# Expert up products as one float32 product each, one W1 copy per block, and a reordered opening: an image block with attention, retrieval attention and a sorted mixture of experts on eight NeuronCores

## The chip, the cores and the metric

The kernel runs on the 8 NeuronCores of one Trainium2 chip. The batch of 16 images is split into two per core; the weights are the same for all, and no core waits for another by the program. The metric is the device time of one execution in microseconds, which is that of the slowest core. Line numbers are those of the kernel before.

## The reference, cut to what matters

Each image is a map of 128 channels by 32 x 32 = 1024 positions. Three layers follow one another.

```python
x = x + conv_attention(group_norm(x))      # 4 heads of 32, relative position logits
t = tokens(x)                              # 1024 tokens of 128
t = t + retrieval_attention(layer_norm(t)) # 8 searches x 2 retrievals, heads of 16
xf = layer_norm(t)
probs = softmax((xf @ Wr) / 2.5); top2 = the two best of 8 experts, weights renormed
for e in range(8):
    h = gelu(xf @ W1[e] + b1[e])           # 128 -> 512, "up"
    out = out + w[:, e] * (h @ W2[e] + b2[e])   # 512 -> 128, "down"
```

Everything is float32. The kernel computes only the two chosen experts of a token: it sorts tokens by expert into slots.

## The kernel before, in words

**Operands.** Many products are made with the type fp32r, a float32 read at reduced precision. To keep accuracy such an operand is split in two, `hi` (rounded) and `lo` (the rest), and a product is the sum of hi*hi, hi*lo and lo*hi. For attention the parts are stacked as rows of one operand (`q_main`, `k_main`, `q_rest`, `k_rest`): SP copies them there with DMAs of 32 rows (`rows_to`, L1738). The keys' operands also hold a one-hot table of the positions (`onehot`), 64 rows for 4 heads, 1 MB, once in `k_main` (rows from 32) and once in `k_rest` (rows from 64); with the relative logits `rw` and `rh` in the queries' operand it adds the position term (`onehot_to`, L1732 to L1734).

**Opening.** `BEFORE` (L110) is the list of pieces that every engine runs through, each with its own part: the group norm of image 0, weights, one-hot table, q, k, relative terms, v, then the group norm of image 1. After it TensorE makes the 32 score products of the first half of image 0 (`max_scores`, L626), from which VectorE takes row maxima (L1420), one at a time. The maxima are turned (L635), rounded by ScalarE (L1103) and sent by SP as a row of `q_main` (`max_to`, L1783). Only then the exponentials' products (`scores`, L649 with `q_main` and L650 with `q_rest`) can begin. TensorE waits for `onehot_in` and for `main1_in` of the head before a head's first product (L620 to L623), and for the maxima and `rest1_in` before the first step.

**Train.** Six groups (`TRAIN`) of 16 steps each follow, one group per image for the first layer and two per image for the second. In a step TensorE makes 4 heads' scores, ScalarE their exponentials into one of three buffers of `probs`, TensorE the products with the values; GpSimd adds pairs of buffers (`add_pair`, L996) for the denominators. ScalarE may refill a buffer only after the sum or the product that reads it. Other work is strewn between the steps by `PLAN`. Piece (5, 6) holds `split_w1` on VectorE (L1624 to L1627: all of W1, 8 x 512 columns, rounded, then subtracted) and, for GpSimd, `scatter1`, which is four of the 16 indirect DMAs of image 0 (L1035) that write tokens to their slots in DRAM.

**Experts.** An image has 23 blocks of 128 slots, each of one expert; so 46 blocks run one after another, image 0 first. Slots come back from DRAM in two loads per image (`load`, L1857), are turned four blocks at a time (`turn_slots`, L827) and split into `xt_hi` (ScalarE, L1127) and `xt_lo` (VectorE, L1321). For block v, W1 of its expert is copied to a fixed place, `w_hi` by ScalarE (L1170) and `w_lo` by VectorE (L1639), four blocks ahead (`W_AHEAD`); TensorE makes 4 x 3 products (`up`, L842 to L844), ScalarE the four gelus (L1281), TensorE 4 products with W2 (`down`, L865), which is plain float32. TensorE's order is up(v), down(v-1). `TAIL` strews the rest between the blocks: attention output, norm, turning, routing and sorting of image 1 in the blocks 1 to 9, its 16 scatters from block 9 on. A pair of scatters waits for `down_done` 13, 14, ... (FIRST_SCATTER). Block 23 is the first of image 1; ahead of it TensorE waits until all 16 scatters have landed and the slots are loaded. Behind block 45 come the store of the last chunk, 16 indirect gathers by GpSimd (L1047), the weighted sum, turning and the output.

**Order.** All orders are written out by hand; each engine goes through its own list in order, and semaphores tie them together. `scratch`, `expo` and `outputs` are rings of PSUM banks: use n waits until use n-3 (or n-2) has been drained.

Of the kernel before, what the change touches and what calls it, by code (L numbers as in the profile page):

```python
# [102 lines left out]
def landed_maxima(this):  # L103
# [6 lines left out]
BEFORE = (("norm", 0), ("weights", 0), ("onehot", 0), ("q", 0), ("k", 0), ("rw_by", 0), ("rh_by", 0), ("rw", 0), ("rh", 0),  # L110
          ("v", 0), ("norm", 1))
# [32 lines left out]
    (5, 6): [("compare1.0", 1), ("compare1.1", 1), ("split_w1", 0), ("share1.0", 1), ("scatter1", 0)],  # L144
# [31 lines left out]
W_AHEAD = 4  # L176
# [102 lines left out]
def build(nc, x, w_qk, w_v, rel_h, rel_w, wq_s, wk_s, wv_r, wq_r, wk_ret, w_out, wr, w1, b1, w2, b2, sorted_x, sorted_y, out):  # L279
# [4 lines left out]
    with ctx:  # L284
# [50 lines left out]
        w1_hi = new("w1_hi", [P, EXPERTS, FF], F32R, at=at_stack[0][0])  # L335
        w1_raw = new("w1_raw", [P, EXPERTS, FF], at=at_stack[0][1])
        w1_lo = new("w1_lo", [P, EXPERTS, FF], F32R, at=at_stack[0][1])
# [100 lines left out]
        w_hi, w_lo = ([new(f"{name}{n}", [P, FF], F32R, at=k_main1 + (W_AHEAD * m + n) * HALF_TILE) for n in range(W_AHEAD)]  # L438
                      for m, name in enumerate(("w_hi", "w_lo")))
        xt_hi, xt_lo = ([new(f"{name}{n}", [P, CHUNK * P], F32R, at=q_rest1 + (2 * m + n) * HALF_TILE) for n in range(2)]  # L440
                        for m, name in enumerate(("xt_hi", "xt_lo")))
# [26 lines left out]
        onehot_made, onehot_in = sem("onehot_made"), sems("onehot_in", IMAGES)  # L468
# [15 lines left out]
        w1_split, linked, out_done = sem("w1_split"), sem("linked"), sem("out_done")  # L484
# [6 lines left out]
        w_hi_copied, w_lo_copied = sem("w_hi_copied"), sem("w_lo_copied")  # L491
# [30 lines left out]
        def _(pe):  # L522
# [38 lines left out]
            def norm(im):  # L561

                pe.wait_ge(made, 5)
                for n in range(2):
                    bank = fill(f"gn{im}{n}")
                    pe.wait_ge(gn_ready[im], n + 1)
                    done(f"gn{im}{n}", pe.matmul(bank[:, 0:1], gn_avg[:], (gn_mv[:, 0:1], gn_var[:])[n], start=True, stop=True))
# [38 lines left out]
            def max_scores(this, n):  # L606
# [223 lines left out]
            def up(v):  # L830
# [8 lines left out]
                hi, lo = xt_hi[c % 2][:, at], xt_lo[c % 2][:, at]  # L839
# [38 lines left out]
            mine = {"norm": norm, "weights": turn_weights, "constants": constants, "rv": rv_piece, "route": route, "rank": rank,  # L878
# [25 lines left out]
            pe.wait_ge(w1_split, 1)  # L904
# [158 lines left out]
        def _(act):  # L1063
# [96 lines left out]
            def copy_w_hi(n):  # L1160

                im, b = divmod(n, BLOCKS)
                if b == 0:
                    act.wait_ge(numbers_ready[im], 1)
                if n == 0:
                    act.wait_ge(w1_split, 1)
                if n >= W_AHEAD:
                    act.wait_ge(*expo.full(f"up{n - W_AHEAD}"))
# [98 lines left out]
            for v in range(IMAGES * BLOCKS):  # L1267
# [6 lines left out]
                if v == 0:  # L1274
                    round_slots(0, 0)
# [628 lines left out]
```

## Time and profile before

| what | value |
|---|---|
| median of 3 runs | 765.86 us (761.28 to 838.01) |
| the profiled execution | 765.6 us |
| its span on the slowest core (core 6) | 763.6 us |
| spans of the eight cores | 748.9 to 763.6 us |
| mean granted TensorE clock, core 6 | 0.884 of full speed |
| instructions on core 6 | 12368 |
| TensorE busy | 661.9 us |

The span runs from the first to the last instruction of a core; about 2 us lie around it. The granted clock is TensorE's, where 1.00 is 2.4 GHz and 0.50 is 1.2 GHz. A row of the timeline merges instructions that follow one another; `x8` counts records. A plain float32 product leaves two records for matmul and two for weight load, an fp32r product one of each. `PEld` is the weight load, which runs beside the products ahead of it. Idle time in square brackets is that of the engine ahead of the row, with what ended it.

### The profile page before, as it was taken

How to read it: one execution, taken by the hardware profiler on the slowest of the kernel's cores; microseconds unless marked ns; L12 is line 12 of the kernel's file. 1: busy time of each engine (PE TensorE's matmuls, PEld its weight loads, DVE VectorE, ACT ScalarE, POOL GpSimd, SP SyncE). 2: the span in 40 equal slices, each digit the busy share in tenths (PEclk: the TensorE clock that was granted, in tenths of full speed). 3: DMA queues.
4: the chain of work that ended last, by engine and by line, in shares of the span. 5: the costliest groups of instructions: out<-in, count | busy, mean ns of one | idle time of the engine just before them, and what ended most of it. 6: DMA issues, size and time to landing. Idle time of an engine off the chain costs nothing.

```text
span 763.6 us, 12368 instructions; the slowest of 8 cores (748.9 to 763.6 us)
## 1 busy us (share of the span) xinstructions
PE 661.9 (87%) x4283; PEld 371.0 (49%) x4283; DVE 421.1 (55%) x903; ACT 356.2 (47%) x745; POOL 353.9 (46%) x378
## 2 busy tenths in 40 slices
PE   3597999999899997999999999988887998899931
PEld 2444555555444342433333433332234998799930
DVE  4584655755347769365776686696142655123233
ACT  2302554354443554455557453355344675347710
POOL 8600444455552556455575575368770005204334
PEclk9856999999999999699999996689597998669985
DMA  4993436050040220044002050000012001312222
GB/s 95 200 213 78 96 92 91 1 159 1 1 76 8 50 37 1 0 67 129 2 1 40 16 142 1 1 4 22 4 47 61 2 30 63 87 39 57 57 73 62
DMA packets 33590, 42.11 MB, mean 55 GB/s; under 512 B 6122, under 2 KB 24474, under 8 KB 33530
## 3 DMA queue, kind: packets, MB, share of 16 engines
q1 hardware_dynamic: 30458, 36.75, 21.9%
q0 software_dynamic: 3072, 4.58, 2.2%
q8 instruction: 35, 0.57, 0.3%
q14 instruction: 25, 0.20, 0.1%
HBM read 11.00 MB, written 9.18 MB: 26 GB/s over the span
## 4 chain that ended last, share of the span: by engine, by line
PE 66%; DVE 11%; POOL 9%; issue 6%; ACT 3%; DMA 3%; SPq 1%; another core or an unknown queue 1%; DVEq 0%; ACTq 0%; POOLq 0%
PE pv_ps L661 10%; PE ps L618 7%; DVE part_max L1420 6%; PE den_ps L675 5%; PE pe L649 4%; POOL probs L996 4%; PE pe L647 4%; PE ps L626 4%; PE ps L542 4%; PE pv_ps L865 3%; PE pe L650 3%; PE pe L844 3%; PE pe L843 3%; PE pe L842 2%; PE den_ps L865 2%
## 5 line engine op out<-in xcount | busy, mean ns | idle before, releaser
L996 POOL TENSOR_TENSOR probs<-probs 128x512 f32<-128x512 f32 x188 | 235.3, 1285 | 240.9 <-PE pv_ps L661 238.9
L1420 DVE TENSOR_REDUCE part_max<-ps 128x1 f32<-128x512 f32 x384 | 246.1, 685 | 119.2 <-PE ps L618 63.2
L1077 ACT ACTIVATE probs<-pe 128x512 f32<-128x512 f32 x384 | 212.0, 596 | 209.8 <-PE pe L647 101.0
L661 PE MATMUL pv_ps<-probs,v 128*32 128x512 f32 x768 | 110.9, 651 | 3.2 <-ACT pv_sb L1211 3.1
L1281 ACT ACTIVATE probs<-pe,bias 128x128 f32<-128x128 f32 x184 | 52.7, 370 | 51.7 <-PE pe L844 47.6
L1035 POOL DMA_INDIRECT sorted_x<-tn,slot_at x32 | 37.9, 1185 | 77.4 <-PE den_ps L865 59.2
L626 PE MATMUL ps<-k_main,q_main 96*128 96x512 f32 x128 | 58.2, 523 | 8.0 <-issue 7.9
L675 PE MATMUL den_ps<-probs,ones_col 128*32 128x512 f32 x392 | 58.0, 667 | 4.6 <-POOL probs L996 4.6
L649 PE MATMUL pe<-q_main,k_main 97*128 97x512 f32 x128 | 56.6, 442 | 5.9 <-issue 3.7
L1047 POOL DMA_INDIRECT y_tok<-sorted_y,slot_at x32 | 30.3, 948 | 65.2 <-PE pv_ps L865 36.6
L618 PE MATMUL ps<-k_rest,q_rest 48*128 48x512 f32 x128 | 50.8, 513 | 9.7 <-DVE part_max L1420 6.6
L842 PE MATMUL pe<-xt_hi,w_hi 128*128 128x128 f32 x184 | 55.2, 300 | 2.6 <-DVE w_lo L1639 2.6
L844 PE MATMUL pe<-xt_hi,w_lo 128*128 128x128 f32 x184 | 53.4, 290 | 0.0
L843 PE MATMUL pe<-xt_lo,w_hi 128*128 128x128 f32 x184 | 53.2, 289 | 0.0
L650 PE MATMUL pe<-q_rest,k_rest 128*128 128x512 f32 x128 | 52.1, 407 | 0.0
L626 PEld LDWEIGHTS ps<-k_main,q_main 96*128 96x128 f32 x128 | 27.2, 218 | 42.8 <-issue 29.6
L618 PE MATMUL ps<-k_main,q_main 48*128 48x512 f32 x128 | 45.7, 470 | 1.8 <-DVE part_max L1420 1.5
L618 PEld LDWEIGHTS ps<-k_rest,q_rest 48*128 48x128 f32 x128 | 21.4, 205 | 49.1 <-issue 26.1
L647 PE MATMUL pe<-q_rest,k_rest 49*128 49x512 f32 x128 | 41.4, 508 | 3.0 <-ACT probs L1077 2.8
L647 PE MATMUL pe<-q_main,k_main 49*128 49x512 f32 x128 | 40.5, 480 | 0.8 <-ACT probs L1077 0.8
L842 PEld LDWEIGHTS pe<-xt_hi,w_hi 128*128 128x128 f32 x184 | 38.1, 207 | 3.6 <-issue 3.6
L1639 DVE CAST w_lo<-w_lo 128x512 fp32r x46 | 19.4, 425 | 36.2 <-PE pe L844 21.5
(247 smaller groups left out, 888.9 us busy)
## 6 DMA issues: line engine op xcount, KB each, us to landing
sorted_x<-gn_avg SPq DMA_DIRECT2D x2, 1472.0 KB, 9.4
sorted_y<-y_sb SPq DMA_DIRECT2D x10, 256.0 KB, 2.4
k_main<-onehot SPq DMA_DIRECT2D x2, 1024.0 KB, 8.3
k_rest<-onehot SPq DMA_DIRECT2D x2, 1024.0 KB, 13.0
w_raw<-in_L_ffn_W SPq DMA_DIRECT2D x1, 2048.0 KB, 8.7
x_slots<-sorted_x SPq DMA_DIRECT2D x2, 768.0 KB, 5.9
x_slots<-sorted_x SPq DMA_DIRECT2D x2, 704.0 KB, 7.8
x<-in_x SPq DMA_DIRECT2D x2, 512.0 KB, 4.9
```

The lines of the kernel that those rows point to most:

```text
L618: done(name, pe.matmul(bank, qs[rows, pair, xb * P:(xb + 1) * P], ks[rows, pair, cols(yh)], start=True, stop=True))
L626: done(name, pe.matmul(bank, qs[0:ROW_MAX, h, xb * P:(xb + 1) * P], ks[0:ROW_MAX, h, cols(yh)], start=True, stop=True))
L647: ins = pe.matmul(bank, ks[rows, h // 2, keys], qs[rows, h // 2, cols(xh)], start=True, stop=True)
L649: pe.matmul(bank, ks[0:ROW_MAX + 1, h, keys], qs[0:ROW_MAX + 1, h, cols(xh)], start=True, stop=False)
L661: ins = pe.matmul(pv_ps[h * 32:(h + 1) * 32, :], v, probs[:, prob_buffer(t * STEPS + n), h, :], start=(yb == 0), stop=(yb == BLK - 1))
L675: ins = pe.matmul(den_ps[h * 32:(h + 1) * 32, :], ones_col[:], data[:, h, :], start=first, stop=last)
L842: pe.matmul(bank[:, rows], w_hi[v % W_AHEAD][:, rows], hi, start=True, stop=False)
L843: pe.matmul(bank[:, rows], w_hi[v % W_AHEAD][:, rows], lo, start=False, stop=False)
L844: ins = pe.matmul(bank[:, rows], w_lo[v % W_AHEAD][:, rows], hi, start=False, stop=True)
L996: pool.tensor_tensor(total[:, h, :], total[:, h, :], probs[:, prob_buffer(G), h, :], ALU.add).then_inc(summed, 1)
L1077: nc.scalar.activation(out_, expo.bank(name), func, **more).then_inc(expo.read(name)[0], 1)
L1420: drained(name, v.tensor_reduce(part_max[:, block, yh:yh + 1], full(name), AX_X, ALU.max))
```

## The change

- The `up` products become plain float32: one product per 128 columns in place of three. W1 is no longer split (`split_w1` goes), and x is no longer split: ScalarE copies the turned slots once (`turned_slots`), VectorE no longer takes part.
- There is one W1 copy per block, by VectorE (`copy_w1`); ScalarE's is gone. The places of `w_hi` and `w_lo` become eight places, filled eight blocks ahead.
- In the opening the one-hot rows of image 0 for `k_rest` are sent behind all other rows of image 0; those of image 1 are sent behind the first row of maxima. The semaphore is split into one for `k_main` and one for `k_rest`; the step's first product waits for the latter.
- The main relative rows of a head (`rw_hi`, `rh_hi`) are sent side by side, so SP waits for both at first.
- `norm` is split in four pieces (`stats`, `mean`, `variance`, `apply`), and those of image 1 are strewn through `BEFORE`; `apply` of image 1 waits until TensorE has made v of image 0.

```diff
-BEFORE = (("norm", 0), ("weights", 0), ("onehot", 0), ("q", 0), ("k", 0), ("rw_by", 0), ("rh_by", 0), ("rw", 0), ("rh", 0),
-          ("v", 0), ("norm", 1))
+BEFORE = (("stats", 0), ("mean", 0), ("variance", 0), ("apply", 0), ("weights", 0), ("onehot", 0), ("stats", 1), ("q", 0),
+          ("mean", 1), ("k", 0), ("variance", 1), ("rw_by", 0), ("rh_by", 0), ("rw", 0), ("rh", 0), ("v", 0), ("apply", 1))
...
-    (5, 6): [("compare1.0", 1), ("compare1.1", 1), ("split_w1", 0), ("share1.0", 1), ("scatter1", 0)],
+    (5, 6): [("compare1.0", 1), ("compare1.1", 1), ("share1.0", 1), ("scatter1", 0)],
...
-W_AHEAD = 4
+W_AHEAD = 8
...
                         if h == 0:
-                            pe.wait_ge(onehot_in[im], 32)
+                            pe.wait_ge(onehot_main_in[im], 16)
...
                     pe.wait_ge(rest1_in[TRAIN[t][0]], REST1)
+                    pe.wait_ge(onehot_rest_in[TRAIN[t][0]], 16)
...
-                pe.wait_ge(w_hi_copied, v + 1)
-                pe.wait_ge(w_lo_copied, v + 1)
+                pe.wait_ge(w1_copied, v + 1)
...
-                    pe.matmul(bank[:, rows], w_hi[v % W_AHEAD][:, rows], hi, start=True, stop=False)
-                    pe.matmul(bank[:, rows], w_hi[v % W_AHEAD][:, rows], lo, start=False, stop=False)
-                    ins = pe.matmul(bank[:, rows], w_lo[v % W_AHEAD][:, rows], hi, start=False, stop=True)
+                    ins = pe.matmul(bank[:, rows], w1_of[v % W_AHEAD][:, rows], xt[c % 2][:, at], start=True, stop=True)
...
-            def round_slots(im, c):
+            def turned_slots(im, c):
...
-                round_part(f"xt{im}_{c}", xt_hi[c % 2][:, 0:n], 0, src=scratch.bank(f"xt{im}_{c}0")[:, 0:n])
+                act.wait_ge(*scratch.full(f"xt{im}_{c}0"))
+                nc.scalar.activation(xt[c % 2][:, 0:n], scratch.bank(f"xt{im}_{c}0")[:, 0:n],
+                                     ACT.Copy).then_inc(scratch.read(f"xt{im}_{c}0")[0], 1)
...
-                for ahead in range(W_AHEAD) if v == 0 else (W_AHEAD - 1,):
-                    if v + ahead < IMAGES * BLOCKS:
-                        copy_w_hi(v + ahead)
...
+            def apply(im):
+                if im > 0:
+                    for k in range(2):
+                        dve.wait_ge(*scratch.full(f"v{im - 1}{k}"))
...
-            def split_w1(_):
-                dve.wait_ge(w1_in, 16)
-                link(v.tensor_copy(w1_hi[:], w1_raw[:]))
-                v.tensor_tensor(w1_lo[:], w1_raw[:], w1_hi[:].bitcast(F32), ALU.subtract).then_inc(w1_split, 1)
...
-                v.tensor_copy(w_lo[n % W_AHEAD][:], w1_lo[:, bass.ds(expert, 1), :].rearrange("p a f -> p (a f)")).then_inc(w_lo_copied, 1)
+                v.tensor_copy(w1_of[n % W_AHEAD][:], w1_sb[:, bass.ds(expert, 1), :].rearrange("p a f -> p (a f)")).then_inc(w1_copied, 1)
...
                 sp.wait_ge(rw_split[im], 1)
+                sp.wait_ge(rh_split[im], 1)
                 for h in range(HEADS1):
                     rows_to(q_main[im], DQ, h, rw_hi[h:P:HEADS1, :], main1_in[im][h])
-                sp.wait_ge(rh_split[im], 1)
-                for h in range(HEADS1):
                     rows_to(q_main[im], 2 * DQ, h, rh_hi[h:P:HEADS1, :], main1_in[im][h])
...
-            onehot_to(0)
+            onehot_to(k_main[0], DQ, onehot_main_in[0])
...
             stack_rest_relative1(0)
-            onehot_to(1)
+            onehot_to(k_rest[0], 2 * DQ, onehot_rest_in[0])
             max_to(0, 0)
+            onehot_to(k_main[1], DQ, onehot_main_in[1])
+            onehot_to(k_rest[1], 2 * DQ, onehot_rest_in[1])
```

SP's queue in the opening begins, behind the loads of x and the early weights, as follows (`k_main_69`, `q_main_68`, `k_rest_71` belong to image 0). Before:

```order
L1734 DMA k_main_69<-onehot 64x4x1024
L1734 DMA k_rest_71<-onehot 64x4x1024
L1738 DMA k_main_69<-k_hi 32x1024 x4
L1738 DMA q_main_68<-q_hi 32x1024 x4
L1738 DMA q_main_68<-rw_hi 32x1024 x4
L1738 DMA q_main_68<-rh_hi 32x1024 x4
```

The same place on SP in the changed kernel:

```order
L1705 DMA k_main_69<-onehot 64x4x1024
L1709 DMA k_main_69<-k_hi 32x1024 x4
L1709 DMA q_main_68<-q_hi 32x1024 x4
L1709 DMA q_main_68<-rw_hi 32x1024
L1709 DMA q_main_68<-rh_hi 32x1024
L1709 DMA q_main_68<-rw_hi 32x1024
```

One transfer of 1 MB has left the place ahead of the rows of the first scores, and the last two kinds alternate by head.

Further on in SP's queue, from the last rest row of image 0 to the first row of image 1 (`k_main_73`, `k_rest_75`). Before:

```order
L1738 DMA q_rest_70<-rh_lo 32x1024
L1734 DMA k_main_73<-onehot 64x4x1024
L1734 DMA k_rest_75<-onehot 64x4x1024
L1783 DMA q_main_68<-max_rows 1x4x512
L1738 DMA k_main_73<-k_hi 32x1024 x4
```

The same place on SP in the changed kernel:

```order
L1709 DMA q_rest_70<-rh_lo 32x1024
L1705 DMA k_rest_71<-onehot 64x4x1024
L1754 DMA q_main_68<-max_rows 1x4x512
L1705 DMA k_main_73<-onehot 64x4x1024
L1705 DMA k_rest_75<-onehot 64x4x1024
L1709 DMA k_main_73<-k_hi 32x1024 x4
```

Ahead of the row of maxima there is now 1 MB in place of 2 MB, and the 2 MB of image 1 follow it.

On TensorE, the end of an `up` and the `down` behind it in the tail (`TENSOR_LOAD number` reads the expert's number). Before:

```order
L842 MATMUL pe<-xt_hi_185,w_hi_179 128x128
L843 MATMUL pe<-xt_lo_187,w_hi_179 128x128
L844 MATMUL pe<-xt_hi_185,w_lo_183 128x128
L842 MATMUL pe<-xt_hi_185,w_hi_179 128x128
L843 MATMUL pe<-xt_lo_187,w_hi_179 128x128
L844 MATMUL pe<-xt_hi_185,w_lo_183 128x128
L859 TENSOR_LOAD number_168
L859 ISA x2
L865 ISA
L865 MATMUL den_ps<-w_sb,probs 128x128
```

A like place on TensorE in the changed kernel, with the whole `up` in its first row:

```order
L837 MATMUL pe<-xt_183,w_of_181 128x128 x4
L852 TENSOR_LOAD number_166
L852 ISA x2
L858 ISA
L858 MATMUL den_ps<-w_sb,probs 128x128
```

Twelve products of an `up` have become four; the `down` behind it stands as before.

## Rows read from the trace of the kernel before

**Rows 1.** Page of the run before: TensorE clock in 40 slices, chain of waits

```profile
PEclk9856999999999999699999996689597998669985
...
PE 66%; DVE 11%; POOL 9%; issue 6%; ACT 3%; DMA 3%; SPq 1%; another core or an unknown queue 1%; DVEq 0%; ACTq 0%; POOLq 0%
```

**Rows 2.** Opening, SP's issues: start us, us, queue, line, what

```profile
15.31 0.77 SPq L1734 DMA_DIRECT2D k_main<-onehot  x1
...
22.64 5.83 SPq L1738 DMA_DIRECT2D k_main<-k_hi  x4
...
34.20 2.51 SPq L1738 DMA_DIRECT2D q_main<-rh_hi  x4
...
51.40 0.59 SPq L1738 DMA_DIRECT2D q_rest<-rh_lo  x1
...
62.96 0.71 SPq L1783 DMA_DIRECT2D q_main<-max_rows  x1
```

**Rows 3.** Opening, VectorE and TensorE: start us, us, engine, [idle before]

```profile
28.24 0.69 DVE L1321 TENSOR_TENSOR rh_lo<-ps,rh_hi 128x512 fp32r<-128x512 f32 x1 [0.24 <-ACT rh_hi L1127]
...
39.95 19.08 PE L626 MATMUL ps<-k_main,q_main 96*128 96x512 f32 x32 [7.86 <-issue]
...
66.03 0.76 PE L649 MATMUL pe<-q_main,k_main 97*128 97x512 f32 x1 [3.72 <-issue]
```

**Rows 4.** DMA latency of the rows that carry the one-hot table

```profile
DMA to landing us min/median/max: 7.3/11.0/13.5
```

**Rows 5.** DMA latency of all transfers into k_rest

```profile
DMA to landing us min/median/max: 2.0/2.4/13.5
```

**Rows 6.** Last train stage, 526 to 541 us: VectorE, GpSimd, ScalarE, TensorE

```profile
526.89 2.52 DVE L1626 CAST w_hi<-w_raw 128x4096 fp32r<-128x4096 f32 x1
...
527.62 2.61 POOL L1035 DMA_INDIRECT sorted_x<-tn,slot_at  x1 [0.30 <-issue]
...
529.44 4.43 DVE L1627 TENSOR_TENSOR w_lo<-w_raw,w_hi 128x4096 fp32r<-128x4096 f32 x1
...
530.54 4.17 POOL L1035 DMA_INDIRECT sorted_x<-tn,slot_at  x1 [0.30 <-ACT probs L1077]
...
530.77 1.09 ACT L1077 ACTIVATE probs<-pe 128x512 f32<-128x512 f32 x2 [0.35 <-PE pe L647]
...
539.70 1.94 PE L675 MATMUL den_ps<-probs,ones_col 128*32 128x512 f32 x8 [2.17 <-POOL probs L996]
```

**Rows 7.** One expert block, 692 to 696 us: weight loads and ScalarE

```profile
692.26 0.97 PEld L865 LDWEIGHTS den_ps<-w_sb,probs 128*128 128x128 f32 x8
...
692.58 1.15 ACT L1281 ACTIVATE probs<-pe,bias 128x128 f32<-128x128 f32 x4 [0.57 <-PE pe L844]
693.16 0.19 PEld L842 LDWEIGHTS pe<-xt_hi,w_hi 128*128 128x128 f32 x1
...
694.50 0.97 PEld L865 LDWEIGHTS den_ps<-w_sb,probs 128*128 128x128 f32 x8
```

**Rows 8.** Chain of waits, 70 to 80 us: start us, us, what, records

```profile
71.49 3.47 PE ps L542 x8
...
79.30 0.24 PE pe L650
```

**Rows 9.** Tail, 606 to 736 us: what TensorE and GpSimd wait for

```profile
606.36 2.15 DVE L1476 TENSOR_SCALAR tn<-t,ln_mv,rs_y 128x128 f32<-128x128 f32 x8
...
608.57 1.09 PE L549 MATMUL ps<-ident,tn 128*128 128x128 f32 x8
...
632.85 0.99 POOL L1035 DMA_INDIRECT sorted_x<-tn,slot_at  x1 [59.24 <-PE den_ps L865]
...
658.80 0.97 POOL L1035 DMA_INDIRECT sorted_x<-tn,slot_at  x1 [0.30 <-issue]
...
667.47 1.12 PE L827 MATMUL ps<-ident,x_slots 128*128 128x128 f32 x4 [3.72 <-DMA x_slots<-sorted_x]
...
735.60 0.94 POOL L1047 DMA_INDIRECT y_tok<-sorted_y,slot_at  x1 [13.02 <-DMA sorted_y<-y_sb]
```

More of the change, by code:

```diff
@@ L332, in build @@
         hidden = probs[:, :, 0, :]
-        w1_hi = new("w1_hi", [P, EXPERTS, FF], F32R, at=at_stack[0][0])
-        w1_raw = new("w1_raw", [P, EXPERTS, FF], at=at_stack[0][1])
-        w1_lo = new("w1_lo", [P, EXPERTS, FF], F32R, at=at_stack[0][1])
+        w1_sb = new("w1_sb", [P, EXPERTS, FF], at=at_stack[0][1])
         w2_sb = new("w2_sb", [P, EXPERTS, FC, P], at=at_stack[0][2])
@@ L437, in build @@
         HALF_TILE = TILE // 2
[L438 to L441, printed above, removed]
+        w1_of = [new(f"w1_of{n}", [P, FF], at=k_main1 + n * HALF_TILE) for n in range(W_AHEAD)]
+        xt = [new(f"xt{n}", [P, CHUNK * P], at=q_rest1 + n * HALF_TILE) for n in range(2)]
         y_sb = [new(f"y_sb{n}", [P, CHUNK, P], at=at) for n, at in enumerate(
@@ L559, in turn_weights, with average @@
                               start=True, stop=True).then_inc(turned, 1)
-            def norm(im):
+            def average(im, n):
                 pe.wait_ge(made, 5)
[L564 to L567, printed above, removed]
+                bank = fill(f"gn{im}{n}")
+                pe.wait_ge(gn_ready[im], n + 1)
+                done(f"gn{im}{n}", pe.matmul(bank[:, 0:1], gn_avg[:], (gn_mv[:, 0:1], gn_var[:])[n], start=True, stop=True))
             def q_piece(im, ks=(0, 1)):
@@ L876, in constants @@
                                      start=True, stop=True))
-            mine = {"norm": norm, "weights": turn_weights, "constants": constants, "rv": rv_piece, "route": route, "rank": rank,
+            mine = {"mean": lambda im: average(im, 0), "variance": lambda im: average(im, 1), "weights": turn_weights, "constants": constants, "rv": rv_piece, "route": route, "rank": rank,
                     "gates": gates, "out": out_piece}
@@ L1334, in rsqrt, with stats @@
                     link(v.scalar_tensor_tensor(y, a, 1.5, y, ALU.add, ALU.mult))
-            def norm(im):
+            def stats(im):
                 dve.wait_ge(x_in[im], 16)
@@ L1343, in norm, with mean @@
                 dve.wait_ge(gn_ready[im], 1)
+            def mean(im):
                 bank = full(f"gn{im}0")
@@ L1671, in out_piece @@
                 copy_out(f"out{im}", lambda k: half(out_sb[im], k))
-            mine = {"norm": norm, "constants": constants, "onehot": make_onehot, "ln1": ln1, "choose1": lambda im: choose(im, 1),
+            mine = {"stats": stats, "mean": mean, "variance": variance, "apply": apply, "constants": constants, "onehot": make_onehot, "ln1": ln1, "choose1": lambda im: choose(im, 1),
                     "choose2": lambda im: choose(im, 2), "ln2": ln2, "route": route, "pick": pick, "rank": slots,
-                    "block_experts": block_experts, "weigh": weigh, "gates": gates, "split_w1": split_w1, "combine": combine,
+                    "block_experts": block_experts, "weigh": weigh, "gates": gates, "combine": combine,
                     "out": out_piece}
@@ L1703, in _ @@
                 if n < IMAGES * BLOCKS:
[L1704 to L1705 removed]
                     for ahead in range(W_AHEAD) if n == 0 else (W_AHEAD - 1,):
                         if n + ahead < IMAGES * BLOCKS:
[L1708 to L1710 removed]
+                            copy_w1(n + ahead)
                 if n > 0 and b % CHUNK == 0:
                     outputs_out(*((im, b // CHUNK - 1) if b else (im - 1, CHUNKS - 1)))
[L1713 to L1714 removed]
                 take_pieces(mine, TAIL.get(n, ()))
@@ L1729, in _, with onehot_to @@
             sp.wait_ge(onehot_made, 1)
-            def onehot_to(im):
+            def onehot_to(tile, row, signal):
                 of_heads = onehot[:].bitcast(F32).rearrange("p (a t) -> p a t", a=1).broadcast_to([2 * SIDE, HEADS1, TOK])
-                for tile, row in ((k_main[im], DQ), (k_rest[im], 2 * DQ)):
-                    sp.dma_start(tile[row:row + 2 * SIDE, :, :].bitcast(F32), of_heads).then_inc(onehot_in[im], 16)
+                sp.dma_start(tile[row:row + 2 * SIDE, :, :].bitcast(F32), of_heads).then_inc(signal, 16)
             def rows_to(stack, row, h, src, signal):
```

46 lines of the change are left out of this document (13 added, 33 removed).

## The prediction

> **What bounds the kernel now.** I read the page first, then its chain of waits, then the timeline of each place that the change touches. The chain lies on TensorE for 66% of the span, and on VectorE and GpSimd for 20% [rows 1]; so TensorE's length counts, but not everywhere. The clock line says where TensorE had to wait: its slices of 19 us fall to 5 and 6 in the opening (slices 3 and 4), to 6 around 535 us and to 6 around 650 to 690 us [rows 1]. Three places lie under the edits.
>
> In the opening, TensorE sits idle for 7.86 us until 39.95, when the first score product finds its operands [rows 3]. SP had issued that head's last row at 34.20 only, and the row took until 39.95 to land [rows 2, 3]. The reader is to see two things. A transfer of these rows takes 2.4 us by the median when nothing is queued ahead [rows 5], and here 5.7. And the first four issues of `k_hi` took 5.83 us where four others took 2.51: SP itself was held up by a full queue [rows 2]. Both come from 2 MB of one-hot rows issued ahead at 15.31, of which the first MB landed after 7.3 us and the slowest after 13.5 [rows 4].
>
> In the last train stage two scatters took 2.61 and 4.17 us where an undisturbed one takes 0.97 [rows 6, 9]; they lie inside the two instructions of `split_w1`, 526.89 to 533.87 [rows 6]. GpSimd's next sum comes late by it, and TensorE waits for GpSimd until 539.70 [rows 6].
>
> In the experts' part TensorE is gapless inside an image: `down` from 692.26 to 693.16, `up` to 694.50 [rows 7]. Between the images it waits for the slots of image 1, until 667.47, behind the last of 16 scatters at 658.80 [rows 9]. Behind the last block, from 735.60 on, GpSimd's gathers and the output set the end; nothing there is edited.
>
> **The change part by part.** The sum is made against the profiled execution, 765.6 us; the median of the runs shown is 765.86, so it stands for that too.
>
> *Opening.* With one MB ahead, `k_main`'s one-hot rows land at 15.31 + 7.3 = 22.6, which is when the k rows are issued (22.64), and SP is no longer held up. The last gate is now the split of `rh`: it ended at 28.24 + 0.69 = 28.9 [rows 3]. The pieces of image 1's norm are put in VectorE's gaps, but they take two more turns of the ring of PSUM banks, so TensorE's relative products wait for VectorE's k rests: I take 1.0 us for that, between 0 and 2. SP issues head 0's `rw_hi` and `rh_hi` at 29.9 and 30.6 (0.63 each, 2.51 for four [rows 2]); 2.4 us later, at 33.2, TensorE can begin in place of 39.95: 6.8 us. What follows up to SP's issue of the maxima, 39.95 to 62.96, is VectorE's 32 maxima and does not change: 23.0 us, so 56.2. The maxima landed 3.1 us after that (66.03), with 2 MB queued ahead [rows 2, 3]; now 2.4 us, so 58.6. The new wait is for the one-hot rows in `k_rest`: eight relative rows from 29.9 take 5.0 us, the 24 rest rows 15.3 as before (36.7 to 52.0 [rows 2]), so the MB is issued at 50.3 and lands 7.3 us later at 57.6, 1.0 us ahead of the maxima. The opening gives 66.0 - 58.6 = 7.4 us. The 2 MB of image 1 are sent behind the maxima; the queue then has nothing else for some 10 us. Queued behind SP's new waits stand only rows that are not needed before the first scores of image 1.
>
> *Split of W1.* GpSimd wins 2.61 + 4.17 - 2 x 0.97 = 4.8 us. The exponentials that its next sum adds end at 531.86 [rows 6], and GpSimd was at work on the scatters until 534.7; so 2.8 us is the least that TensorE gets. The most is this with the clock: slice 29 shows 6 [rows 1], half clock behind the wait for about 10 us of dense work; if it didn't fall, about 4.6 us more, 7.4 in all. I take 4.0, nearer the row than the hope.
>
> *Up products.* A plain float32 product is in the trace, in the same shape: `down`, 128 x 128 weights by 128 columns, leaves 8 records in 692.26 to 693.16, 0.90 us for four products [rows 7]. `up` now has 12 records in 693.16 to 694.50, 1.34 us; its records and those of `down` have the same pitch, 0.112 us. So `up` goes to 0.90 and the block from 2.24 to 1.80: 0.44 less. ScalarE's cover: its gelus run from 692.58 to 693.73 [rows 7], and `down` of that block would be due at 692.26 + 0.90 + 0.90 = 694.06; 0.33 us of slack stays. The W1 copy of ScalarE and the split of x by VectorE lie beside TensorE and count nothing but at the very start, where the first `up` waits for them.
>
> *Image 0's blocks.* The first scatter of image 1 waits for 13 blocks: 13 x 0.44 = 5.7. The start gives about 1 (no rest of x, but eight copies at once). Against it, VectorE's norm of image 1 ends at 606.36 + 2.15 = 608.5, and TensorE turned it at 608.57, without slack [rows 9]: with four blocks shortened TensorE waits there, and once more behind ScalarE's change of tables. I take back 2.2; the first scatter comes 4.5 us earlier. From there the scatters are the path: 16 in 632.85 to 659.77, 26.9 us, where the pitch without waiting is 0.97 + 0.30 = 1.27, 20.3 in all [rows 9]. A pair, 2.54, is longer than a block, so GpSimd alone sets it: 6.6 less. Part of the 26.9 is a pause of the whole core of some microseconds (the 1% of "another core or an unknown queue" [rows 1]) which can come back anywhere: I give back 2.0. From the last scatter to 667.47, landing and loading, 7.7 us stay. TensorE then is idle for about 10 us, which costs nothing but the low clock that it has there now.
>
> *Image 1's blocks.* 23 x 0.44 = 10.1 us. GpSimd's gathers of image 0 go one per block with 1.25 us each, below 1.80. From 735.60 on 28.0 us stay.
>
> Sum: -7.4 - 4.0 - 4.5 - 6.6 + 2.0 - 10.1 = -30.6, so 765.6 - 30.6 = 735.0.
>
> **Rivals.**
>
> *A plain product costs more than two records' time.* At 512 columns it does: eight records of `L542`, which is plain float32, take 3.47 us, 0.87 per product of two records, where an fp32r product of 512 columns takes 0.24 [rows 8], 3.6 times. Were it four times here too, `up` would be 16 x 0.112 = 1.79 in place of 1.34: +0.45 x 46 = +20.7, less the 11.4 of opening and split, +9.3: 775, slower than before. It decides from about 0.40 us per product. The row of `down` speaks against it: 0.225 in the very shape. At 128 columns both kinds have the pitch of a record's weight load.
> The Trainium skill, FP8 and Floating Point Precision, section TensorE Precision Notes, says that a true float32 product takes four passes of the array; the 512 columns agree with it. By that rule three fp32r products would be cheaper than one plain one, and the time would be the 775 of this rival; `down`'s row says otherwise for 128 columns.
>
> *Image 0's blocks give nothing*, because VectorE's chain and GpSimd's scatters with their pauses hold the load of image 1 where it is: -7.4 - 4.0 - 10.1 = -21.5, 744. For it speaks the norm without slack, against it that 13 blocks stand ahead of the first scatter.
>
> *The clock stays up*: 3.4 more at the split and some 3 in the opening, where the first 5 us of steps ran at half clock (slice 4 shows 6): 729. For it: the idle time ahead of the maxima shrinks from 7.9 to about 3 us. Against it: in the maxima TensorE still works for less than half of VectorE's time.
>
> *The rest one-hot rows become the gate*: if the MB takes 13.5 us, the longest seen [rows 4], step 0 begins at 63.8 and the opening gives 2.2: 740.
>
> **How the numbers follow.** The forecast has 0.54, the dear product 0.03, nothing from image 0 0.17, the clock 0.18, the one-hot gate 0.08. The range must take in 744 and 729 with a few microseconds for the slowest core: 726 to 746. About 2% (15 us) can be told from no change here. All cases but the first rival end under 750.5; I leave a little for several of them together: faster by over 2% 0.94, within 2% 0.05, slower by over 2% 0.01 (a dear product with a low clock).
>
> **What would show it.** The first score product near 33 us, the first step near 58.6 and waiting for the maxima, not for `k_rest`; no scatter above 2 us near 520, `add_pair` of the stage at once behind them; in the blocks 8 records per `up` and a period of 1.80 us; scatters at 1.27 us pitch without pauses and a long wait of TensorE at the load of image 1; the last stage of 28 us as it was. A period above 2.0 us, or a first scatter less than 2 us earlier than the shift of the tail's start, would make it wrong.

## The result and the profile after

The changed kernel takes 0.964 of the time of the kernel before, 95% interval 0.959 to 0.969; in medians 742.9 against 765.6 us. The ratio is that of the fast runs alone, while the medians hold all ten runs of each kernel, in some of which cores of one die show a lower granted clock and the time is some per cent longer. The profiled execution of the changed kernel takes 735.2 us, with a span of 732.9. The forecast was 735.0 in 726 to 746. The total lies near the forecast, but four of its terms do not: their misses cancel, and that is luck.

Single cores lose some microseconds here and there in either kernel (the slowest core was 6 before and is 0 after), so stages are compared by the median over the eight cores of the distance between two events, each read from the timeline of its core. The distances, in us:

```
                                        before  after   gain   forecast
start to the first step                  66.0    61.3    4.7     7.4
first step to SP's issue of the last
  stage's maxima                        417.9   418.0   -0.1     0
from there to the first turned slots     97.0    86.3   10.7     4.0
from there to image 1's first scatter    51.0    46.7    4.3     4.5
first to last of the 16 scatters         23.5    23.3    0.2     4.6
last scatter to image 1's first load      6.6     7.5   -0.9     0
load to the first of the last gathers    66.9    54.7   12.2    10.1
behind it                                27.8    27.8    0.0     0
sum                                                     31.1    30.6
```

The ratio gives less, 0.036 x 765.6 = 27.6 us. A whole time is that of the slowest core and not of the median one: core 0 of after gained only 2.9 us in the last stage, at half clock in its first 30 us.

The page of after, TensorE's clock and the chain of waits; they answer to [rows 1]:

```profile
PEclk9956999999989999799999999675699899969975
...
PE 66%; POOL 10%; DVE 8%; issue 6%; SPq 4%; DMA 4%; ACT 3%; DVEq 1%; POOLq 0%; ACTq 0%
```

SyncE's queue is on the chain with 4% where it had 1%, which fits an opening that now ends with a transfer. SP's issues in the opening, the timeline of after (start us, us, queue, line, what), beside [rows 2]:

```profile
22.49 3.71 SPq L1709 DMA_DIRECT2D k_main<-k_hi  x4
...
49.28 0.59 SPq L1709 DMA_DIRECT2D q_rest<-rh_lo  x1
49.91 0.67 SPq L1705 DMA_DIRECT2D k_rest<-onehot  x1
57.13 0.72 SPq L1754 DMA_DIRECT2D q_main<-max_rows  x1
```

and TensorE's two rows there, beside [rows 3]:

```profile
34.12 2.34 PE L622 MATMUL ps<-k_main,q_main 96*128 96x512 f32 x4 [4.02 <-issue]
...
61.56 0.77 PE L645 MATMUL pe<-q_main,k_main 97*128 97x512 f32 x1 [5.08 <-DMA k_rest<-onehot]
```

The reader is to see that the four issues of `k_hi` are shorter than before but not free (3.71, was 5.83), that the first score product begins 5.8 us earlier, and that the first step waits for the one-hot rows in `k_rest`, 11.5 us after their issue.

The last train stage by stretches of 5 us on core 6, of the kernel before (TensorE's busy time, its records, the granted clock, DMA share, GB/s). GpSimd's late sum ends TensorE's wait at 539.70 [rows 6]:

```profile
528.00:533.00 5.00, 4.65 (x32) 1.00 0.05 16
533.00:538.00 5.00, 2.54 (x11) 0.77 0.04 13
538.00:543.00 5.00, 3.30 (x14) 0.50 0.02 3
543.00:548.00 5.00, 5.00 (x24) 0.50 0.00 0
548.00:553.00 5.00, 5.00 (x20) 0.53 0.00 0
```

and of after, same core, same place of the program:

```profile
522.00:527.00 5.00, 4.88 (x29) 1.00 0.17 54
527.00:532.00 5.00, 4.26 (x30) 1.00 0.02 3
532.00:537.00 5.00, 5.00 (x40) 1.00 0.00 0
537.00:542.00 5.00, 3.71 (x28) 1.00 0.00 0
```

Before, TensorE waits, the clock is at half (1.2 GHz) for 17 us, and 13 of them, from 539.70 on, are dense work with 20 to 24 records in 5 us. After, it never waits long, the clock stays at 2.4 GHz in this stretch, and 5 us hold up to 40 records. Here most of the 10.7 us seem to lie; e1 tests it.

The tail of after, core 0: GpSimd's first and last scatter of image 1, TensorE's first load of it, and the last stage; they answer to [rows 9]:

```profile
622.48 0.98 POOL L1027 DMA_INDIRECT sorted_x<-tn,slot_at  x1 [53.01 <-PE den_ps L858]
...
643.14 0.96 POOL L1027 DMA_INDIRECT sorted_x<-tn,slot_at  x1 [0.30 <-issue]
...
704.82 0.94 POOL L1039 DMA_INDIRECT y_tok<-sorted_y,slot_at  x1 [11.10 <-DMA sorted_y<-y_sb]
```

```profile
650.71 1.11 PE L824 MATMUL ps<-ident,x_slots 128*128 128x128 f32 x4 [10.99 <-DMA x_slots<-sorted_x]
```

The 28 us behind 704.82 are as before. A block's weight loads, beside [rows 7]:

```profile
660.22 0.97 PEld L837 LDWEIGHTS pe<-xt,w_of 128*128 128x128 f32 x8
661.11 0.97 PEld L858 LDWEIGHTS pv_ps<-w_sb,probs 128*128 128x128 f32 x8
662.01 0.97 PEld L837 LDWEIGHTS pe<-xt,w_of 128*128 128x128 f32 x8
```

`up` has 8 records and takes 0.89 us like `down`; a block is 662.01 - 660.22 = 1.79 us, forecast 1.80.

### The profile page after: what moved, and what is told of

It is laid out like the page before. It is cut to its first block, busy times and chain, and to the rows that moved or that the text cites. A ratio compares the mean times of both kernels' runs of the same rounds, so it can differ in the third digit from the quotient of the medians.

```text
span 732.9 us, 11736 instructions; the slowest of 8 cores (721.9 to 732.9 us)
## 1 busy us (share of the span) xinstructions
PE 638.0 (87%) x4099; PEld 343.5 (47%) x4099; DVE 408.8 (56%) x889; ACT 330.8 (45%) x699; POOL 348.2 (48%) x378
## 4 chain that ended last, share of the span: by engine, by line
PE 66%; POOL 10%; DVE 8%; issue 6%; SPq 4%; DMA 4%; ACT 3%; DVEq 1%; POOLq 0%; ACTq 0%
PE pv_ps L657 12%; PE ps L614 8%; PE den_ps L671 6%; PE pe L643 5%; PE pe L645 4%; PE pe L837 4%; PE ps L622 4%; SPq L1709 4%; PE ps L539 3%; PE pe L646 3%; POOL probs L988 3%; DVE part_max L1407 2%; POOL sorted_x L1027 2%; PE pv_ps L858 2%; POOL y_tok L1039 2%
## 5 line engine op out<-in xcount | busy, mean ns | idle before, releaser
L657 PE MATMUL pv_ps<-probs,v 128*32 128x512 f32 x768 | 114.8, 673 | 3.2 <-ACT pv_sb L1192 3.1
L1027 POOL DMA_INDIRECT sorted_x<-tn,slot_at x32 | 31.2, 974 | 65.3 <-PE den_ps L858 53.3
L614 PE MATMUL ps<-k_rest,q_rest 48*128 48x512 f32 x128 | 53.5, 544 | 5.3 <-DVE part_max L1407 4.0
L837 PE MATMUL pe<-xt,w_of 128*128 128x128 f32 x368 | 50.9, 283 | 1.5 <-DVE w_of L1621 1.5
L837 PEld LDWEIGHTS pe<-xt,w_of 128*128 128x128 f32 x368 | 46.5, 198 | 2.8 <-issue 2.8
L614 PEld LDWEIGHTS ps<-k_main,q_main 48*128 48x128 f32 x128 | 18.9, 185 | 41.2 <-issue 22.7
L645 PEld LDWEIGHTS pe<-q_main,k_main 97*128 97x128 f32 x128 | 24.9, 194 | 26.2 <-issue 20.0
L643 PEld LDWEIGHTS pe<-q_rest,k_rest 49*128 49x128 f32 x128 | 17.4, 212 | 34.2 <-issue 29.3
```

Source lines behind the costliest of these rows:

```text
L614: done(name, pe.matmul(bank, qs[rows, pair, xb * P:(xb + 1) * P], ks[rows, pair, cols(yh)], start=True, stop=True))
L643: ins = pe.matmul(bank, ks[rows, h // 2, keys], qs[rows, h // 2, cols(xh)], start=True, stop=True)
L645: pe.matmul(bank, ks[0:ROW_MAX + 1, h, keys], qs[0:ROW_MAX + 1, h, cols(xh)], start=True, stop=False)
L657: ins = pe.matmul(pv_ps[h * 32:(h + 1) * 32, :], v, probs[:, prob_buffer(t * STEPS + n), h, :], start=(yb == 0), stop=(yb == BLK - 1))
L837: ins = pe.matmul(bank[:, rows], w1_of[v % W_AHEAD][:, rows], xt[c % 2][:, at], start=True, stop=True)
```

## The experiments

Their stages, in the medians of the table above (in us; "last stage" is the row from the last stage's maxima to the first turned slots, "image 1" the row from its load to the last gathers):

```
                            first   last   turned slots  scatters  image 1
                            step    stage  to scatter
before                      66.0    97.0      51.0        23.5      66.9
after                       61.3    86.3      46.7        23.3      54.7
e1  W1 passes back          61.2    96.1      46.9        23.4      56.0
e2  old opening             65.8    89.1      46.7        23.2      54.6
e3  opening alone           60.6    95.5      50.8        23.7      65.8
e4  up of three products    61.2    92.9      50.2        23.4      65.8
e5  GpSimd late             61.1    94.9      48.3        23.8      55.4
e6  passes later            60.4    98.3      48.2        23.7      55.1
e7  1 MB more ahead         66.1    92.7      46.7        23.2      54.6
e8  scatters from block 9   60.5    87.4      41.8        23.1      53.0
e9  up of one product       61.0    87.8      46.4        23.1      48.2
e10 changed kernel again    60.6    88.5      46.7        23.3      54.7
e11 e8 again                60.8    88.0      43.3        23.6      52.7
e12 four copies ahead       60.7    87.3      46.0        23.2      54.8
```

Medians of the cores are compared because single cores lose much where no edit lies: from the first step to the last stage's maxima core 2 of e2 took 442.8 us, core 0 of e9 442.7 and core 0 of e10 435.2, where the medians lie at 418 to 419. The column "last stage" moves by itself as well. A core whose clock was at half in the stage's first 30 us takes 93 to 98 us in after, the others 83 to 89, and how many cores begin so differs from run to run. So the runs on the passes are compared by the two groups too, the cores that begin fast and those that begin at half clock (mean us of the stage, and how many cores):

```
                          mean clock in the first 30 us
                          0.72 or more    0.50 to 0.52
before                     95.7 (7)        99.6 (1)
after                      85.7 (6)        95.7 (2)
e1  W1 passes back         94.9 (5)       100.2 (3)
e5  GpSimd late            89.9 (4)        98.8 (4)
e6  passes later           92.5 (4)       100.3 (4)
```

The single terms of 3 to 10 us lie near or under what so few whole times can tell, so most verdicts rest on the stages.

**e1, the passes over W1 back.** Their results go into a tile that nobody reads; `up` stays a plain product.

```diff
-    (5, 6): [("compare1.0", 1), ("compare1.1", 1), ("share1.0", 1), ("scatter1", 0)],
+    (5, 6): [("compare1.0", 1), ("compare1.1", 1), ("split_w1", 0), ("share1.0", 1), ("scatter1", 0)],
+                dve.wait_ge(w1_in, 16)
+                link(v.tensor_copy(w1_hi[:], w1_sb[:]))
+                link(v.tensor_tensor(w1_hi[:], w1_sb[:], w1_hi[:].bitcast(F32), ALU.subtract))
```

> The changed kernel with VectorE's two passes over W1 put back at their old place between two scatters; their results go into a tile that nobody reads. Theory A (the traces of after): the passes cost GpSimd's two long scatters, and then half clock behind TensorE's wait (520 to 580 us), which the forecast left out: 8 to 12 us on most cores, ratio to the kernel before 0.974 to 0.980. Theory B (the forecast's term): 4.0 us, ratio 0.969. In the trace: two scatters of about 2.6 and 4.2 us again, and for A the stretch 540 to 550 us at a granted clock near 0.5 where the changed kernel has 1.0.

Ratio 0.971 (0.962 to 0.979), which holds both theories. The stage tells them apart: 96.1 us in place of 86.3, 9.8 us, theory A. By groups it is 9.2 us on cores that begin fast and 4.5 on those that begin at half clock, so what the passes cost depends on the clock that they meet. GpSimd's rows on core 0:

```profile
518.95 2.85 POOL L1028 DMA_INDIRECT sorted_x<-tn,slot_at  x1 [0.30 <-issue]
522.10 4.87 POOL L1028 DMA_INDIRECT sorted_x<-tn,slot_at  x1 [0.30 <-issue]
```

and the clock on the same core, in the same columns as above:

```profile
528.00:533.00 5.00, 0.79 (x1) 0.59 0.05 16
533.00:538.00 5.00, 4.78 (x20) 0.50 0.00 0
538.00:543.00 5.00, 5.00 (x22) 0.50 0.00 0
543.00:548.00 5.00, 5.00 (x28) 0.70 0.00 0
```

These windows hold 17 us at half clock, as many as before. On core 4 no scatter was long (0.95 to 1.12 us), since the passes came beside the additions there: eight of them took 14.15 us in place of 9.8.

**e5 and e6, which part of the passes costs.** e5 has no passes, but more work of GpSimd; e6 has the passes, beside GpSimd's additions.

```diff
+            def dummy(_):
+                pool.wait_ge(w1_in, 16)
+                for e in range(4):
+                    pool.tensor_tensor(w1_hi[:, e, :], w1_sb[:, e, :], w1_sb[:, e + 1, :], ALU.add)
```

> The changed kernel, with four more additions of 128 x 512 on GpSimd behind its eighth scatter of the last train stage (some 4.96 us, into a tile that nobody reads), and no work added on VectorE. The measure is the time from SP's issue of the last stage's maxima (near 480 us) to the first turned slots: median 86.3 us in the changed kernel, 97.0 in the kernel before, 96.1 with the passes over W1 put back (e1). Theory A: what the passes cost is GpSimd's lateness, and the half clock behind TensorE's wait for it: 93 to 98 us here too. Theory B: VectorE's own 7 us make the loss: 86 to 89 us here. Theory C: only GpSimd's lateness, without the clock: 90 to 91 us.

```diff
+                adds = GH * sum(1 for t in range(GROUPS) for n in range(1, STEPS, 2)
+                                if (t, n) < (5, 7) and n % BLK // 2 in POOLED[2 * t + n // BLK])
+                dve.wait_ge(summed, adds + 1)
```

> The changed kernel with VectorE's two passes over W1 put back, but behind GpSimd's first addition after its eighth scatter: beside GpSimd's additions in place of its scatters, in VectorE's idle time near 525 us. Same measure as e5. If only scatters are held up by VectorE's passes: 86 to 89 us, as without passes. If any work of GpSimd is held up by them: 93 to 98 us, with additions longer than 1.24 us.

e5: ratio 0.973 (0.960 to 0.986), stage 94.9, which is in theory A's range; theory B falls as the whole cause, since VectorE had nothing more to do. But the cores fall into two groups. Four, at half clock in the first 30 us, took 98.2 to 99.8, near what e1's cores of that group took (98.7, 99.0 and 103.0). The other four took 88.3 to 91.6, which is nearer to theory C, where e1 has 92.0 to 96.1. That is 3.1 and 4.2 us above the cores of after in the same group. The clock falls here too, but for less time: on core 3 for 7 us, on core 0 of e1 for 17. In the second 30 us of the stage the granted clock is 0.94 to 1.00 on the six cores of after that begin fast, 0.81 to 0.89 on the four of e5, and 0.78 to 0.87 on the five of e1. So a late GpSimd alone costs 3 to 4 us, short fall included, and on cores that begin fast the passes cost 5 us more than that: on core 0 of e1 they make GpSimd 5.8 us late (2.85 + 4.87 - 2 x 0.97), where the added sums make it 4.95, and the fall is longer. Why it is longer, e5 doesn't show; a part of VectorE's own 6.9 us isn't excluded.

e6: stage 98.3 us, ratio 0.973 (0.951 to 0.995), too wide to say anything. On core 3 VectorE's passes

```profile
526.06 5.73 DVE L1617 CAST w_hi<-w_sb 128x4096 fp32r<-128x4096 f32 x1 [4.27 <-POOL probs L989]
...
531.82 5.38 DVE L1618 TENSOR_TENSOR w_hi<-w_sb,w_hi 128x4096 fp32r<-128x4096 f32 x1
```

(2.52 and 4.43 us before) lie beside GpSimd's additions

```profile
524.66 4.97 POOL L989 TENSOR_TENSOR probs<-probs 128x512 f32<-128x512 f32 x4
529.81 15.85 POOL L989 TENSOR_TENSOR probs<-probs 128x512 f32<-128x512 f32 x8 [0.19 <-PE pv_ps L658]
```

where eight take 9.83 us in e5. Not only scatters are held up but sums too, and VectorE's passes become 4.2 us longer. The stage's 98.3 looks as bad as e1's 96.1, but half of e6's cores began at half clock. Among those that began fast three took 90.4 to 90.8 us and one 98.0, on average 2.4 less than in e1. So the later place is perhaps somewhat cheaper, and still costs 6.8 us beside after.

The Trainium skill, SBUF — State Buffer, section Who interferes with whom, says that VectorE and GpSimd have one pair of ports in common, which one instruction takes as an exclusive lock, and names copies and casts among the operations of VectorE that can take it. The rows agree for the cast: the scatter of 2.61 us ends at 530.23, 0.82 behind the end of the cast at 529.41 [rows 6]. Of a `tensor_tensor` with both inputs in SBUF the same section of the Trainium skill says that it contends with GpSimd's reads and not, by inference, with the writing of descriptors. Here the scatter of 4.17 us began 1.10 behind the subtraction's start and ended 0.84 behind its end, at 534.71. The measurement decides: this subtraction, which writes fp32r, held a scatter up as the cast did. Whether it did so by the offsets that the scatter reads from SBUF (`slot_at`) or otherwise, no run shows.

**e2 and e3, the opening alone and undone.** e3 puts the changed opening into the kernel before; e2 undoes it in the changed kernel.

```diff
-            onehot_to(0)
+            onehot_to(k_main[0], DQ, onehot_main_in[0])
...
-            onehot_to(1)
+            onehot_to(k_rest[0], 2 * DQ, onehot_rest_in[0])
             max_to(0, 0)
+            onehot_to(k_main[1], DQ, onehot_main_in[1])
+            onehot_to(k_rest[1], 2 * DQ, onehot_rest_in[1])
```

> The changed kernel with the opening of the kernel before (both one-hot copies of both images ahead of their rows, norm of image 1 in one piece at the end). Theory A (DMA bytes bound the start of the first step): 4.5 to 5 us are lost, ratio 0.970. Theory B (the forecast's term): 7.4 us, ratio 0.974. First score product near 40 us, first step near 66 us in both.

> The kernel before with the changed kernel's opening alone. Theory A: first score product near 34 us, first step near 61.5 us behind the one-hot rows in k_rest, 4.5 us gained, ratio 0.994. Theory B (the forecast): first step at 58.6, 7.4 us, ratio 0.990.

First step at 65.8 in e2 and at 60.6 in e3: the opening is worth 4.5 us in the changed kernel and 5.4 in the kernel before. Ratios 0.973 (0.966 to 0.979) and 0.987 (0.979 to 0.994). e2's interval holds both theories. e3's holds B and just reaches A's 0.994, with a middle below both, but its first steps at 60.0 to 62.1 are A's. The edits of the opening were always made together: how much of it the moved MB gives, how much the rows sent head by head and the strewn norm, no run shows.

**e7, one MB more ahead of the one-hot rows.**

```diff
             stack_rest_relative1(0)
+            onehot_to(k_rest[1], 2 * DQ, onehot_rest_in[1])
             onehot_to(k_rest[0], 2 * DQ, onehot_rest_in[0])
```

> The changed kernel with image 1's one-hot rows of k_rest (1 MB) sent ahead of image 0's in place of behind the maxima. Theory A (the queue is full from 30 us on, and bytes ahead decide): the first step begins 5 us later than 61.3 (median of the cores), at 65.5 to 67, and waits for the one-hot rows. Theory B (the 11.5 us of the one-hot transfer are its own, transfers go side by side): 61 to 62.5. Ratio by A 0.970, by B 0.964.

First step at 66.1 (63.9 to 67.9), 4.8 us later, theory A. On core 6:

```profile
66.50 0.77 PE L645 MATMUL pe<-q_main,k_main 97*128 97x512 f32 x1 [9.47 <-DMA k_rest<-onehot]
```

1 MB in 4.8 us is 0.21 MB per us, near what the queue moves in this stretch (173 to 205 GB/s); the windows of after, core 0 (clock, DMA share, GB/s):

```profile
38.00:46.00 8.00, 0.50 1.05 205
46.00:54.00 8.00, 0.50 1.06 173
54.00:62.00 8.00, 0.50 1.03 199
```

Bytes ahead of the first step decide when it starts. The ratio, 0.968 (0.955 to 0.980), is too wide to say anything.

**e4 and e9, what a product costs.** e4 issues each quarter of `up` three times in fp32r, e9 once; the type of both operands becomes fp32r. Both leave the rests out, and e4's hidden values are three times as large.

```diff
-                    ins = pe.matmul(bank[:, rows], w1_of[v % W_AHEAD][:, rows], xt[c % 2][:, at], start=True, stop=True)
+                    for r in range(3):
+                        ins = pe.matmul(bank[:, rows], w1_of[v % W_AHEAD][:, rows], xt[c % 2][:, at], start=r == 0, stop=r == 2)
```

> The changed kernel with up as three fp32r products of the same copy and the same slots, 12 records per block, so without rests (the hidden values are three times as large). Nothing else of the change is undone. Theory A: the block is 2.24 us again; image 0's blocks cost 4.2, image 1's 10.3, and the longer stretch at half clock behind the load 2.4: 17 us, ratio 0.986. Theory B (the forecast's terms for the blocks and the scatters): 19.2 us, ratio 0.989, of which 4.6 by shorter scatters; A says the pitch and the sum of the scatters stay as they are.

> The changed kernel with up as one fp32r product per quarter, 4 records per block in place of 8, without any rest (less exact hidden values). Theory A: at 128 columns a record costs its 0.112 us whatever its kind, so the four products take 0.45 us, and four plain ones 0.90, that is a plain product is two records and nothing more; the block would be 1.34 us if ScalarE's gelus (1.15 us in a row per block) did not then bound it: 1.34 to 1.6 us, and the stretch from image 1's load to its last gathers (54.9 us median in after) shrinks by 4 to 10 us. Theory B (a plain product costs four fp32r ones, the rival of the prediction): the four products here would take 0.22 us, and the records would stand at 0.056 us.

e4: ratio 0.980 (0.975 to 0.986). Image 0's blocks cost 3.5 us more and image 1's 11.1, less than the 12.7 of theory A; the scatters stay at 23.4, against theory B. e9: ratio 0.956 (0.950 to 0.961), image 1 gains 6.5 us more. Its weight loads on core 2:

```profile
663.98 0.53 PEld L837 LDWEIGHTS pe<-xt,w_of 128*128 128x128 f32 x4
664.73 0.97 PEld L858 LDWEIGHTS pv_ps<-w_sb,probs 128*128 128x128 f32 x8 [0.23 <-issue]
665.62 0.53 PEld L837 LDWEIGHTS pe<-xt,w_of 128*128 128x128 f32 x4
```

Four records in 0.53 us, as eight in 0.97: 0.11 apart, so theory A. The block shown is 1.64 us, and `down`'s load waits 0.23 ahead of it. The row names no releaser; ScalarE's gelus of two blocks run there in a row (eight in 2.43 us from 663.46), so they are the likely one.

**e8, e10 and e11, a better version.** In after the slots of image 1 were known at 605.54 on core 3, and the first scatter began at 611.33, since it waits for 13 blocks.

```diff
-FIRST_SCATTER, FIRST_GATHER = 13, 26
+FIRST_SCATTER, FIRST_GATHER = 9, 26
```

> The changed kernel with the first scatter of image 1 let go behind 9 blocks in place of 13. In the trace of after (core 3) the slots are known at 605.7, the first scatter begins at 611.3 behind its 13th block, and TensorE idles 11.75 us before image 1's load. If the scatters are the path: they begin 5 us earlier, the wait shrinks to about 6.5 us, and the time falls by 5 us, ratio 0.957. If VectorE's copies and GpSimd's scatters now collide, or the half clock comes back elsewhere: 0.964 as the changed kernel.

> The changed kernel once more, as the one to set e9, e11 and e12 against on the same chip. Ratio 0.960 to 0.968, first step 61.3, last stage 83 to 99 us by the clock of its first 30 us, first scatter 46.7 us behind the first turned slots.

> The kernel of e8 once more, beside the changed kernel. If its gain is real: first scatter 41.8 us behind the first turned slots in place of 46.7, and 5 us (0.7%) less than e10: ratio 0.953 to 0.961. If e8's 0.949 was luck of the clock alone: the same ratio as e10.

e8: ratio 0.949 (0.930 to 0.969). e10: 0.963 (0.958 to 0.968), e11 on the same chip 0.958 (0.953 to 0.964), medians 744.6 and 734.7 us. In the stages the first scatter comes 4.9 us earlier in e8 and 3.4 in e11, and from the load on 1.7 and 2.0 us more are won. Core 0 of e8, GpSimd and then TensorE:

```profile
612.81 1.12 POOL L1027 DMA_INDIRECT sorted_x<-tn,slot_at  x1 [48.13 <-DVE slot_at L1566]
```

```profile
641.51 1.12 PE L824 MATMUL ps<-ident,x_slots 128*128 128x128 f32 x4 [6.60 <-DMA x_slots<-sorted_x]
```

Now VectorE's slots release the first scatter, and TensorE waits 6.60 us in place of 10.99. The gain from the load on lies on one die alone. On cores 4 to 7 of e8 TensorE waits at most 1.02 us for the load, the clock stays up, and the stage takes 50.8 to 51.3 us; on cores 0 to 3 it waits 6.60 to 7.96 us, the clock is at half behind it, and the stage takes 54.6 to 55.1. First core 4, then core 0 (PE, PEld, DVE, ACT, POOL busy, clock, DMA share, GB/s):

```profile
640.00:650.00 10.00, 10.00 (x91) 9.71 (x90) 3.85 (x8) 5.80 (x20) 0.00 (x0) 1.00 0.12 35
```

```profile
641.00:651.00 10.00, 9.49 (x51) 8.94 (x52) 2.60 (x5) 2.24 (x7) 0.00 (x0) 0.57 0.33 85
```

e11 shows the same with the dies exchanged (50.8 to 50.9 on cores 0 to 3, 54.6 to 55.5 on 4 to 7), while in after both dies take 54.1 to 55.5. From the load to the last gathers the one die of e8 spends no time at half clock, the other 8 to 9 us. So 4 of image 1's 54.7 us go with the half clock that stands behind a long wait for the load. Both traces show 3 to 5 us earlier scatters; that the whole time falls by them is likely (0.5% on the same chip), but the intervals of e10 and e11 overlap.

**e12, four copies ahead.**

```diff
-W_AHEAD = 8
+W_AHEAD = 4
```

> The changed kernel with W1 copied four blocks ahead in place of eight. Theory A (the depth covers VectorE's norm of image 1, some 8 us in a row near 583 to 591, in which it copies nothing; four blocks are 7.2 us): TensorE waits there for VectorE's copies, 1 to 4 us in all, and the first scatter comes 48 to 51 us behind the first turned slots. Theory B (depth is without effect): 46.7 us and no wait for w_of beyond the 1.5 us of after. Image 1's blocks unchanged in both.

Theory A falls. First scatter 46.0 us behind the turned slots, image 1 54.8, median 738.2 us beside 744.6 of e10. TensorE waits for `w_of` ahead of the first block (1.42 to 1.90 us, as in e10), and on four cores once more, 0.22 to 0.28 us, in image 0's blocks. The depth of eight buys nothing that shows in the stages.

## Why the prediction was right in sum and wrong in terms

*Opening, 4.7 for 7.4.* The issues came as forecast: first score product 34.1 for 33.2, maxima 57.1 for 56.2. The step that failed is "the MB is issued at 50.3 and lands 7.3 us later at 57.6, 1.0 us ahead of the maxima". It was issued at 49.9 and took 11.5. The 7.3 was that of the first MB at 15.31, with no rows ahead of it [rows 2, 4]; here the rests' rows, issued in a row, stood ahead, and e7 shows that 1 MB more ahead costs 4.8 us. The rival of the one-hot gate had the mechanism, with the first step at 63.8; it was 61.3.

*Split, 10.7 for 4.0.* The first part held: none of image 0's first eight scatters takes more than 1.12 us on any core, and GpSimd's next sum follows at once (five cores) or waits for TensorE itself (three). The step that failed is "nearer the row than the hope": I saw the half clock behind the wait, priced it at 4.6 us, and then took 4.0 for both together. The hope was too small as well. Slice 29 of [rows 1] shows 5 and not 6, and the windows above show 17 us at half clock, 13 of them dense work in place of my 10. e1 gives 9.8 for the passes alone. A GpSimd that is late by 5 us is worth 3 to 4 of it (e5), and on cores already at half clock that is most of the 4.5 that the passes cost there; on the others the rest goes with the longer stretch at half clock. What makes that stretch longer with the passes stays open. The rival "the clock stays up" had the mechanism at the split, with 7.4 in all; in the opening it didn't come true, the clock is 0.50 from 38 to 62 us (windows under e7).

*Image 0's blocks, 4.3 for 4.5.* Right in its sum, less so in its parts: the products were to give 5.7, and e4 gives 3.5 to them.

*Scatter chain, 0.2 for 4.6.* The step that failed is "16 in 26.9 us, where the pitch without waiting gives 20.3". On cores 0 to 3 the chain took 21.9 to 22.1 us before and 21.2 to 22.1 after; on cores 4 to 7, core 6 with its 26.9 among them, 25.0 to 27.0 before and 24.6 to 26.2 after. On core 6 a pause of the whole core lies in it: TensorE, VectorE and ScalarE are all idle for over 3 us until 645 or 646. In e10, on another chip, the longer chains are on cores 0 to 3 (24.6 to 26.2). There was next to nothing to win: GpSimd's pitch and pauses that the edit doesn't touch set the chain before and after. I had read one core and given back only 2.0 us for its pauses.

*Image 1's blocks, 12.2 for 10.1.* The product's price was right: 1.79 us per block, 8 records, and the dear plain product didn't come; e4 and e9 show the same 0.11 us per record for 12, 8 and 4 records. The rest of the gain goes with the stretch at half clock behind the load, which I had left out: summed from the load to the last gathers the cores of before spend 7 to 15 us at half clock (median 12.5), those of after 7 to 10 (median 7.9), and by my estimate 4.6 us less at half clock is worth 2.3. That this stretch costs what it seems to, the two dies of e8 and e11 show. Before, on core 6, TensorE's windows (us, PE, PEld, DVE, ACT, POOL busy, clock, DMA share, GB/s) show

```profile
670.00:680.00 10.00, 10.00 (x51) 9.78 (x50) 3.55 (x7) 2.77 (x8) 0.00 (x0) 0.50 0.07 21
680.00:690.00 10.00, 10.00 (x82) 10.00 (x81) 1.84 (x4) 6.63 (x20) 1.75 (x2) 0.88 0.04 9
```

and after, on core 0,

```profile
650.00:660.00 10.00, 9.29 (x54) 8.74 (x55) 2.79 (x5) 2.52 (x8) 0.00 (x0) 0.61 0.33 86
660.00:670.00 10.00, 10.00 (x92) 10.00 (x91) 3.27 (x7) 6.82 (x25) 2.90 (x3) 1.00 0.22 62
```

*The end*: 27.8 us as before.

So 735.0 is a sum in which 2.7, 0.2 and 4.4 us too much, and 0.9 for the load that I had at nothing, stand against 6.7 and 2.1 too little. The price of a product was understood; that the total fits is luck.

## What to carry to other kernels

Compare a stage over all cores before a term is taken from the slowest one: a pause of that core looks like work that can be saved. Price a removed wait of TensorE with the work behind it, not alone: where the rows show half clock after the wait, the stretch behind it can cost more than the wait (a wait of 2.17 us here, and 13 us of dense work at half clock behind it). Where the clock is at half already, the same wait costs less (4.5 for 9.2 us in e1). And where a queue is full, time a transfer by the bytes ahead of it, not by the latency that it had in a quiet place.

## What the runs showed of the hardware

VectorE's pass over 128 x 4096 elements and GpSimd's additions held each other up: eight additions 15.85 for 9.83 us, the two passes 11.11 for 6.95. A subtraction with an fp32r output held up an indirect DMA's issue until 0.84 us behind its own end. And at 128 columns fp32r and plain float32 records follow one another at the same 0.11 us, so that a plain product costs two fp32r ones there, where at 512 columns it costs 3.6 [rows 8]. By a quarter of the times at 512 columns an fp32r record would take 0.06 us and a plain one 0.11: it is the fp32r record that gets no cheaper. That its weight load holds it is likely, but not shown by a run of its own.
